# A decoder layer's router computed on unnormalised rows, with centred router weights and per-row scaling afterwards

### What does this kernel compute?

```python
x = x + _L0_ffn_ref(_layernorm(x, axis=-1), router_weight, router_bias, expert_bias)

def _L0_ffn_ref(hidden_states, router_weight, router_bias, expert_bias):
    flat = hidden_states.reshape(T, H)
    logits = jnp.einsum('th,eh->te', flat, router_weight) + router_bias
    scores = jax.nn.softmax(logits, axis=-1)
    topk_w, topk_idx = jax.lax.top_k(scores, 8)
    w_sum = topk_w.sum(axis=-1, keepdims=True)
    w_dense = jnp.zeros((T, E)).at[jnp.arange(T)[:, None], topk_idx].add(topk_w)
    bias_mix = jnp.einsum('te,eh->th', w_dense, expert_bias)
    out = flat * w_sum + bias_mix
```

### Which lines change?

The raw rows of `X` are turned, one to two per slot, instead of normalised rows in batches. The router weights are centred first: ScalarE sums each expert's weights, GpSimd takes the mean away. The logits are then scaled by one over the spread of the row; the top eight are picked from logits instead of softmax scores; one over the softmax sum is multiplied in at the end. The row's own share becomes one ScalarE scaling of `X` with a factor and an offset that GpSimd makes. The batches hold 3, 2 and 3 rows instead of 3, 3 and 2. The statistics are written in place without a copy. Left out of the diff are the declarations of tensors and semaphores; `sumT` lies where `xn3` lay, and `rw` right behind it.

```diff
...
@@ -239,7 +244,9 @@
         Q_PARTS, K_PARTS, PART = (0, 1, 0), (0, 0, 1), 2 * SD
         SLOTS = NB * NU
 
-        BATCHES = [(0, 3), (3, 6), (6, 8)]
+        BATCHES = [(0, 3), (3, 5), (5, 8)]
+        PICKED = -3.0e38
+        SUMS_TURNED = {3: (0, 1), 4: (2,), 5: (3,), 6: (4,), 7: (5,)}
         MIX_BANK = [2, 3, 6, 2, 3, 6, 7, 0]
 
         def piece_at(slot):
...
@@ -522,6 +529,32 @@
                 if m >= 3:
                     split_low(0, 0, GH + m - 3)
 
+            steps = [0]
+
+            def small_step(ins):
+
+                steps[0] += 1
+                ins.then_inc(pool_step, 1)
+                pool.wait_ge(pool_step, steps[0])
+
+            def center_router():
+
+                pool.wait_ge(rw_summed, 1)
+                small_step(nc.gpsimd.tensor_scalar(rw_mean[:], rw_sum[:], 1.0 / E, 0.0, ALU.mult, ALU.add))
+                nc.gpsimd.tensor_scalar(rw_mid[:], rw[:], rw_mean[:, 0:1], 0.0, ALU.subtract, ALU.add)\
+                    .then_inc(rw_ready, 1)
+
+            def own_share(k):
+
+                a, z = BATCHES[k]
+                pool.wait_ge(wsum_ready, k + 1)
+                small_step(nc.gpsimd.tensor_tensor(share[:, a:z], wsum[:, a:z], lrs[:, a:z], ALU.mult))
+                small_step(nc.gpsimd.tensor_tensor(gain[:, a:z], share[:, a:z], rstd[:, a:z], ALU.mult))
+                small_step(nc.gpsimd.tensor_tensor(drop[:, a:z], gain[:, a:z], mean_var[:, a:z, 0], ALU.mult))
+                small_step(nc.gpsimd.tensor_scalar(factor[:, a:z], gain[:, a:z], 1.0, 0.0, ALU.add, ALU.add))
+                nc.gpsimd.tensor_scalar(offset[:, a:z], drop[:, a:z], -1.0, 0.0, ALU.mult, ALU.add)\
+                    .then_inc(share_ready, 1)
+
             def group(g, i, last):
                 for b in range(NB):
                     n = CROSS0 + g * NU + b
...
@@ -535,11 +568,11 @@
 
                         pool.wait_ge(s_ready, ONE + CROSS0 + (g + ahead - 1) * NU + half * 4 + 4)
                         rotary_sum(g * 8 + LEAD + b, half, head, (LEAD + b) % 2)
-                    if last and b == 2:
-
+                    if last and b == 1:
                         pool.wait_ge(qp_done, ONE + NG * 8)
                         pool.wait_ge(rope_ab, ONE + NG * 8)
-
+                        center_router()
+                    if last and b == 2:
                         pool.wait_ge(prob_ready, ONE + 2 * (n + 3))
                         nc.gpsimd.memset(wdT[NE:P, :], 0.0).then_inc(rest_zero, 1)
                         pool.wait_ge(rest_zero, 1)
...
@@ -551,6 +584,8 @@
                     group(g2 * 2 + i, i, False)
             group(NG - 2, 0, False)
             group(NG - 1, 1, True)
+            for k in range(len(BATCHES)):
+                own_share(k)
 
 
         @block.scalar
...
@@ -774,17 +809,25 @@
             for u in range(2):
                 exponentials(u, CROSS0 + u, CROSS0 + u - 1)
 
-            def copy_rows(k):
-
+            def copy_row(b):
+
+                act.wait_ge(sumT_ps, b + 1)
+                nc.scalar.copy(sumT[:, :, b * P:(b + 1) * P],
+                               bank[b % 2][:].rearrange("p (c t) -> p c t", c=EC)).then_inc(sumT_ready, 1)
+
+            def router_exponentials(k):
+                act.wait_ge(top_ready, k + 1)
                 for b in range(*BATCHES[k]):
-                    act.wait_ge(xn3T_ps, b + 1)
-                    nc.scalar.copy(xn3T[:, :, b * P:(b + 1) * P],
-                                   bank[b % 2][:].rearrange("p (c t) -> p c t", c=EC)).then_inc(xn3T_ready, 1)
-
-            def router_exponentials(k):
-                a, z = BATCHES[k]
-                act.wait_ge(lsh_ready, k + 1)
-                nc.scalar.activation(lex[:, a:z, :], lsh[:, a:z, :], ACT.Exp).then_inc(lex_done, 1)
+                    last = nc.scalar.activation(lex[:, b, :], lg[:, b, :], ACT.Exp, bias=low_top[:, b:b + 1], scale=1.0,
+                                                accum_out=lsum[:, b:b + 1])
+                last.then_inc(lex_done, 1)
+
+            def add_own(k):
+                act.wait_ge(share_ready, k + 1)
+                for b in range(*BATCHES[k]):
+                    last = nc.scalar.activation(X[:, b, :], X[:, b, :], ACT.Identity, bias=offset[:, b:b + 1],
+                                                scale=factor[:, b:b + 1])
+                last.then_inc(own_done, 1)
 
             def copy_weights(k):
                 a, z = BATCHES[k]
...
@@ -801,8 +844,6 @@
 
                     act.wait_ge(y_done, ONE + g * NU + b)
                     nc.scalar.copy(oT_h[:], bank[6][:].rearrange("p (h q) -> p h q", h=GH)).then_inc(oT_hs, 1)
-                    if last and b == 4:
-                        copy_rows(0)
                     if b + 2 < NB or not last:
                         exponentials(b % 2, n + 2, n + 1)
                     if not last:
...
@@ -811,18 +852,24 @@
                             act.wait_ge(av_done, ONE + CROSS0 + g * NU)
                             values_high(g + 1, 1 - i)
                         continue
+                    if b == 0:
+                        act.wait_ge(ffn_in, 48)
+                        nc.scalar.activation(rw_mid[:], rw[:], ACT.Copy, accum_out=rw_sum[:, 0:1])\
+                            .then_inc(rw_summed, 1)
                     if b == 2:
                         act.wait_ge(rwT_ps, 1)
                         nc.scalar.copy(rwT[:], bank[5][:, 0:EC * NE].rearrange("p (c n) -> p c n", c=EC))\
                             .then_inc(rwT_ready, 1)
-                    if b in (3, 6):
-                        spread_of(*BATCHES[b // 3 - 1], 2 * NB + b)
+                    for turned in SUMS_TURNED.get(b, ()):
+                        copy_row(turned)
+                    if b == 5:
+                        load_table(ACT.Sqrt)
+                        spread_of(0, 5, 2 * NB + 5)
                         load_table(ACT.Exp)
-                    if b == 5:
+                    if b == 6:
                         router_exponentials(0)
+                        load_table(ACT.Sqrt)
                     if b == 7:
-                        copy_rows(1)
-                        router_exponentials(1)
                         copy_weights(0)
 
             for g2 in range(NG // 2 - 1):
...
@@ -830,13 +877,17 @@
                     group(g2 * 2 + i, i, False)
             group(NG - 2, 0, False)
             group(NG - 1, 1, True)
-            load_table(ACT.Sqrt)
+            copy_row(6)
+            add_own(0)
+            copy_row(7)
             spread_of(*BATCHES[2], 3 * NB)
             load_table(ACT.Exp)
-            copy_rows(2)
+            router_exponentials(1)
+            router_exponentials(2)
             copy_weights(1)
-            router_exponentials(2)
+            add_own(1)
             copy_weights(2)
+            add_own(2)
 
 
         @block.vector
...
@@ -852,10 +903,7 @@
 
                 nc.vector.bn_stats(stats[:, 0, :], row(X, b)).then_inc(stats_done, 1)
                 dve.wait_ge(stats_done, n + 1)
-                nc.vector.bn_aggr(one_row[:], stats[:, 0, :]).then_inc(aggr_done, 1)
-                dve.wait_ge(aggr_done, n - NB + 1)
-                nc.vector.tensor_copy(row(mean_var, b), one_row[:]).then_inc(mv_done, 1)
-
+                nc.vector.bn_aggr(row(mean_var, b), stats[:, 0, :]).then_inc(mv_done, 1)
                 dve.wait_ge(mv_done, n + 1)
 
             def invert_spread(n, first_row=0, end_row=NB):
...
@@ -1115,68 +1163,42 @@
                 ins.then_inc(ffn_step, 1)
                 dve.wait_ge(ffn_step, steps[0])
 
-            def norm_rows(k):
-
-                invert_spread(5 + k, *BATCHES[k])
-                for b in range(*BATCHES[k]):
-                    normed(xn3[:, b, :], b).then_inc(xn3_ready, 1)
-
-            def route_logits(k):
+            def route_pick(k):
 
                 a, z = BATCHES[k]
-                wide = [P, z - a, NE]
                 dve.wait_ge(lg_ps, k + 1)
-                logit_bank = bank[5][:, a * NE:z * NE].rearrange("p (b n) -> p b n", n=NE)
-                step(nc.vector.tensor_tensor(lg[:, a:z], logit_bank,
-                                             rb_row[:].unsqueeze(1).to_broadcast(wide), ALU.add))
-                step(nc.vector.tensor_reduce(lmax[:, a:z], lg[:, a:z], AX.X, ALU.max))
-                nc.vector.tensor_tensor(lsh[:, a:z], lg[:, a:z], lmax[:, a:z].unsqueeze(2).to_broadcast(wide),
-                                        ALU.subtract).then_inc(lsh_ready, 1)
-
-            def route_scores(k):
-
-                a, z = BATCHES[k]
-                wide = [P, z - a, NE]
-                dve.wait_ge(lex_done, k + 1)
-                step(nc.vector.tensor_reduce(lsum[:, a:z], lex[:, a:z], AX.X, ALU.add))
-                step(nc.vector.reciprocal(lrs[:, a:z], lsum[:, a:z]))
-                step(nc.vector.tensor_tensor(lsc[:, a:z], lex[:, a:z], lrs[:, a:z].unsqueeze(2).to_broadcast(wide),
-                                             ALU.mult))
-
```

(164 more changed lines are left out.)

### What did one profiled run look like?

One profiled execution on the slowest core, in us unless ns is written; L12 is line 12 of the kernel. 1 busy time (PEld: TensorE's weight loads), 2 busy tenths in 40 slices (PEclk: granted clock), 3 DMA queues, 4 the chain that ended last, 5 costly groups with the idle time before them and its releaser, 6 DMA issues.

```text
span 839.7 us, 14856 instructions
## 1 busy us (share of the span) xinstructions
PE 778.9 (93%) x4440; PEld 635.9 (76%) x4440; DVE 553.6 (66%) x1995; ACT 433.9 (52%) x1456; POOL 379.5 (45%) x431
## 2 busy tenths in 40 slices
PE   7667899999989878999999999999999999999997
PEld 6555677777777665788888888888888888888773
DVE  5373646646645567776777777677676776777787
ACT  4455576676666693344453454443444444444642
POOL 5363444444434342755455554455454554454200
PEclk9778999999999999999999999999999999999998
DMA  9653233233233013311211211211212112000002
GB/s 328 138 165 105 81 105 105 73 108 104 73 107 99 32 50 126 114 38 30 86 38 38 88 32 33 89 39 62 62 30 89 38 39 87 28 13 15 1 1 101
DMA packets 64702, 62.75 MB, mean 75 GB/s; under 512 B 4688, under 2 KB 50912, under 8 KB 64624
## 3 DMA queue, kind: packets, MB, share of 16 engines
q1 hardware_dynamic: 64144, 60.67, 23.7%
q0 software_dynamic: 480, 1.14, 0.5%
HBM read 46.06 MB, written 15.73 MB: 74 GB/s over the span
## 4 chain that ended last, share of the span: by engine, by line
PE 71%; DVE 9%; ACT 6%; DMA 6%; SPq 4%; issue 3%; POOL 0%; ACTq 0%; DVEq 0%
PE bank L1271 9%; PE bank L1273 9%; PE bank L1272 9%; PE bank L1598 7%; PE bank L1602 7%; PE bank L1599 7%; PE bank L1538 7%; PE bank L1279 4%; ACT exps L582 3%; PE bank L1385 3%; DMA q_stack<-q_split 3%; SPq L317 3%; PE bank L1631 2%; PE bank L1629 2%; PE bank L1628 2%
## 5 line engine op out<-in xcount | busy, mean ns | idle before, releaser
L450 POOL TENSOR_TENSOR probs<-exps,rsums 128x256 f32<-128x256 f32 x256 | 163.6, 653 | 179.9 <-DVE rsums L886 176.0
L582 ACT ACTIVATE exps<-neg_scores,neg_max 128x128 f32<-128x128 f32 x512 | 199.3, 393 | 36.8 <-DVE neg_max L878 36.0
L799 ACT CAST pT_h<-bank 128x512 fp32r<-128x512 f32 x64 | 37.3, 583 | 136.9 <-PE bank L1279 136.9
L1271 PE MATMUL bank<-xn2T_l,wq_h 128*128 128x512 f32 x256 | 105.3, 412 | 1.5 <-DVE X L956 0.8
L1598 PE MATMUL bank<-wo_l,oT_h 128*128 128x512 f32 x256 | 100.4, 392 | 0.3 <-issue 0.3
L1273 PE MATMUL bank<-xn2T_h,wq_l 128*128 128x512 f32 x256 | 100.1, 391 | 0.0
L1272 PE MATMUL bank<-xn2T_h,wq_h 128*128 128x512 f32 x256 | 99.9, 390 | 0.0
L1599 PE MATMUL bank<-wo_h,oT_h 128*128 128x512 f32 x256 | 99.7, 389 | 0.0
L582 ACT ACTIVATION_READ_ACCUMULATOR exps<-neg_scores,neg_max 128x1 f32 x512 | 97.5, 190 | 0.0
L803 ACT CAST oT_h<-bank 128x512 fp32r<-128x512 f32 x64 | 37.6, 587 | 114.8 <-PE bank L1631 114.8
L515 POOL TENSOR_TENSOR Q<-ra,rb 128x512 f32<-128x512 f32 x64 | 83.8, 1310 | 17.9 <-DVE rb L1086 17.9
(11 more groups left out here) (169 smaller groups left out, 1695.0 us busy)
## 6 DMA issues: line engine op xcount, KB each, us to landing
ring<-in_L_xattn_Wq SPq DMA_DIRECT2D x32, 256.0 KB, 2.8
ring<-in_L_xattn_Wo SPq DMA_DIRECT2D x32, 256.0 KB, 2.6
q_stack<-q_split SPq DMA_DIRECT2D x48, 128.0 KB, 2.8
k_cross<-kxT SPq DMA_DIRECT2D x8, 512.0 KB, 3.2
v_cross<-vx SPq DMA_DIRECT2D x8, 512.0 KB, 2.9
k_g<-k_cross SPq DMA_DIRECT2D x8, 512.0 KB, 4.0
v_in<-v_cross SPq DMA_DIRECT2D x8, 512.0 KB, 5.4
X<-in_x SPq DMA_DIRECT2D x8, 256.0 KB, 4.9
```

What stands on the lines that cost most here:

```text
L450: nc.gpsimd.tensor_tensor(probs[:, i, h], exps[:, i, h], rsums[:, i, h].unsqueeze(2).to_broadcast([P, UH // 2, P]), ALU.mult)\
L582: last = nc.scalar.activation(exps[:, i, h, :], neg_scores[:, i, h, :], ACT.Exp, bias=neg_max[:, i, h:h + 1], scale=-1.0, accum_out=sums[: ...
L1271: nc.tensor.matmul(ps, a_h, b_l, start=(first and t == 0), stop=False)
```

### How fast was the old version?

| | |
|---|---|
| median of three runs | 837.69 us (836.19 to 841.72) |
| the profiled execution | 841.66 us, span 839.7 us |
| busy: TensorE, VectorE, ScalarE, GpSimd | 778.9, 553.6, 433.9, 379.5 us |
| chain that ended last | TensorE 71%, VectorE 9%, ScalarE 6%, DMA 6% |
| start of the last group's value products | slot 1 773.5 us, slot 3 783.7 us, slot 4 790.3 us |
| last projection ends, last sum ends | 819.85 us, 837.3 us |

### What did the forecast say?

TensorE was taken to set the pace in the last head group, and a VectorE, ScalarE and TensorE chain the end. 3.8 + 0.6 - 0.5 - 1.0 = 2.9 us slower gave 840.5 us, range 834 to 845.5.

### What happened to the run time?

Run time went up by 0.59%.

The changed kernel took 845.29 us (median of 21 runs, 843.64 to 849.91), and the kernel before, over 21 runs, 841.14 us (836.19 to 844.35): a ratio of 1.0059, 95% interval 1.0046 to 1.0071. That is some 5 us slower (0.0059 x 841.14), with an interval of 3.9 to 6.0 us. The profiled executions span 842.7 us after and 839.7 us before.

The account below looks back on a forecast made before the run.

Parts of the forecast that it names:

- the wait: Slot 0 of the last group: ScalarE's sum of router weights waits for all three router loads; 3.8 us lost.
- the change within 1%: Case that the whole kernel's time stays within 1% of the kernel before; chance 0.83.
- 0.6 us in slot 2: Slot 2 of the last group: TensorE waits for the weights that GpSimd centres; 0.6 us lost.
- slots 3 to 7: Last group: table loads and normalised rows saved, against new waits in slots 5 and 6; 0.5 us gained.
- the copies of the statistics: Copies of the row statistics that are gone; 1.0 us gained.
- two late hand-overs of probabilities: Slots 5 and 6: table switches come back, so TensorE waits for probabilities; two waits of 2.5 us each.
- table loads that left slot 3: Slot 3: its table loads go, and with them much of the 2.3 us that TensorE waited for probabilities.
- Behind the last projection: Tail behind the last slot: VectorE sheds about 4 us, other router work is added; counted as even.
- ScalarE's table loads: Switches of ScalarE's tables at 1.28 us each: two in slot 5, one in slot 6.

### Why was the prediction right about the wait and wrong about what followed it?

The prediction was 2.9 us slower; about 5 us (3.9 to 6.0) were measured. The forecast time of 840.5 us took the three runs' median of 837.69 us as its base; over 21 runs the kernel before stands at 841.14 us, so that time lay under the kernel it was compared with. The 845.29 us are just inside the range of 834 to 845.5 us, and the change within 1% had been given the largest chance. In the two profiles the terms of the sum come to 3.0 us, close to the 2.9 forecast, but that is luck: all terms but the wait were off, by 0.7 to 2 us each, and the errors cancel.

**The main cause.** The last head group has eight slots, one for each row of 128 tokens; a slot's value product, values times probabilities, is where the stretches here are cut. In slot 0 ScalarE sums the router weights ahead of the next probabilities, and waits there for router loads that are still under way. TensorE loses 3.8 us by that wait and 1.9 us by the lower clock behind it. With that sum moved one slot later, and the turning of the centred weights with it, the kernel took 840.14 us, 1.0002 of the one before (0.9963 to 1.0041), against 845.29 us. In the trace the last group shrank from 77.75 to 72.10 us, all of it ahead of slot 3. The wait put by itself into the kernel before made it 848.01 us, 1.0097 (1.0060 to 1.0135).

**Right: the wait.** The prediction put 3.8 us on it, from the load's issue, its 3.0 us to landing, the sum and the cast. The stretch from slot 0 to slot 1 grew from 6.82 to 10.65 us, by 3.83 us; TensorE was idle for 3.65 us of it.

**Failed: what the wait leaves behind it.** The prediction added 0.6 us in slot 2, for TensorE waiting for the weights that GpSimd centres, and held no term for TensorE's clock behind the new idle stretch. In the change the 0.6 us did not show: the stretch from slot 2 to slot 3 took 5.29 us, and 5.31 before. The clock did: the stretch from slot 1 to slot 2 grew from 4.83 to 6.74 us, by 1.91 us. After the idle 3.65 us TensorE's granted clock averaged 0.75 over those 6.74 us, part of it at the lower of its two levels, 1.2 instead of 2.4 GHz; the scores took 1.91 us instead of 1.06. With 14 products on TensorE in the wait, whose result is not used, the clock stayed at 1.00 and slot 2 followed after 5.15 us. The Trainium skill, page "TensorE: Matmul & The Clock Gate", Part 1, states that the clock falls to 1.2 GHz after idling and returns to 2.4 GHz with work. By that, the trace agrees: 0.75 behind the idle stretch, 1.00 from slot 2 to slot 3. But with the 14 products the group did not get shorter: TensorE then waited 1.52 us for GpSimd, whose subtraction over 64 x 512 took 2.02 us. Two delays ran side by side, so either of them alone is worth little; the wait for the loads stands ahead of both.

**Wrong: the balance of the rest.** The prediction put 1.5 us of gain on all else: 0.5 us in slots 3 to 7 and 1.0 us from the copies of the statistics.

- Slots 3 to 7: two late hand-overs of probabilities, at 2.5 us each, were forecast behind the table switches of slots 5 and 6. TensorE waited 1.92 and 1.38 us for them, and behind the first its granted clock was 0.54 over 3.56 us. The stretch from slot 3 to slot 7's value product grew by 2.09 us in spite of the table loads that left slot 3. Slot 7 itself, up to the end of the last projection, fell from 10.83 to 6.22 us in the two profiles; two other kernels with the router of before took 9.51 and 9.71 us there at a granted clock of 1.00, against 0.84 in the 10.83 us. The gain was larger than forecast, and so was what ate it.
- Behind the last projection: forecast even, measured 21.40 against 19.85 us. VectorE's work there fell from 14.86 to 10.49 us, which did not help. The router works in three batches of rows, and the second batch's products with the expert rows moved behind the last batch's logits and top eight, which VectorE's order now puts ahead of the second batch's weights: the products started at 831.48 us instead of 828.56 us, and took 3.68 us for four instructions at a granted clock of 0.54. This part of the cause is read from the trace; no run tried another order there.
- The copies: 1.5 to 2.2 us in all by the traces of self-attention, an estimate, more than the 1.0 us forecast. The kernel before with only the copies gone took 838.05 us, 0.9982 (0.9952 to 1.0012), so the time alone does not prove it.

Without the wait, then, the change cannot be told from the kernel before. From slot 3 to the end, three kernels with the router of before took 54.17, 55.31 and 56.04 us, and three with the new one 55.07, 55.63 and 55.77 us (a fourth took 60.17 us, with a granted clock of 0.73 from slot 7 on). What slot 7 gains is spent in slots 5 and 6 and in the tail.

**ScalarE's table loads.** They took 1.28 us each, as forecast. The Trainium skill, page "ScalarE: Activation LUTs", section "What ACT_TABLE_LOAD costs", states 1283 ns for the load and about 1380 ns more of draining for each switch. The load agrees; in this trace the next instruction started within 0.02 us of its end, so the measured 1.3 us decide here.

**What stays open.** The terms of the two profiles add up to 3.0 us, the span's difference, where the runs give 3.9 to 6.0. The stretch from slot 7 to the end took 30.68 us in the profile of before at a granted clock of 0.87, and 29.95 and 28.83 us in two kernels with the same router at 0.91 and 0.99: single executions scatter there by nearly 2 us, and the profile of before has the longest of the three. With nothing counted behind slot 3, 5.7 us for the wait and the clock, less 1.5 to 2.2 us for the copies, plus 0.5 us for the stretch between self-attention and the last group (450.1 against 449.6 us), gives 4.0 to 4.7 us, an estimate within what the runs give.

### What carries over to other kernels?

An instruction placed in an engine's order takes its waits with it: before moving a small sum into a slot, look up when its operand lands, and what stands behind it on that engine. A new idle stretch of TensorE costs its own length and often the lower clock behind it (here behind 3.65 and 1.92 us, though not behind 1.72 us in slot 4 of the kernel before); but before counting both as recoverable, see which other wait ends in the same place. Work taken off an engine shortens a tail only if the order of the work that is left, on that engine or another, does not hold later products back.

### What did the runs show of the hardware that was not expected?

- GpSimd's subtraction of one number per partition over 64 x 512, written with a second step that adds 0, took 2.02 us, longer than its addition of two 128 x 512 operands (1.29 us), though it has half the partitions.
- A product of two 128 x 128 operands in f32 is two instructions of 0.11 us: 14 products showed as 28 instructions in 3.29 us, 30 as 60 in 6.86 us.
- The slots repeat closely: from slot 1 to slot 2 three kernels without the wait took 4.83, 4.85 and 4.82 us. The tail does not: in the kernel with 14 added products the clock was 0.60 over the 6.7 us from slot 7's value product, and it ended 32.74 us behind it, against 27.62 us in the change.
- The stretch between the end of self-attention and the last group took 450.1 us in all four kernels with the changed router and 449.6 us in the three with the router of before, though its instructions are the same. What makes these 0.5 us isn't known.
